# A transformer layer with ALiBi attention between two mixture-of-experts FFNs: the position bias as rows of q and k and narrow bf16 products

## What was changed

The bias is now made for blocks of 32 tokens. Between different blocks it comes from 42 rows of q and 42 of k, 7 blocks times three bf16 parts times two terms, which replace the 6 far rows. They are made on chip from iotas (`places`), three bf16 parts of the slopes (`slope_parts`, GpSimd), integer tables (`row_steps`, `row_integers`, VectorE) and 16 products of slope and step (`row_slope`, ScalarE, dense steps 8 to 23). 39 transfers from SBUF to SBUF (`bias_row`) put them into the three buffers of q and k, spread over the 31 blocks by `bias_rows`. Within a block of 32 it is added by four bf16 products (`near`) of 96 contraction rows (32 keys or queries times three parts) and 64 columns (2 heads times 32) for each unit. The integers of these are made at dense steps 6 and 11, the slopes at step 18. The identity in fp32r, the four 128x128x16 tables, their 32 high parts (ScalarE) and 32 low parts (VectorE, between blocks), and the far rows' trip through DRAM are gone.

```diff
+def bias_rows(n):
+    first = [0, 2, 4, 6, 8, 9, 10, 11, 12, 13] + [13 + (26 * j + 20) // 21 for j in range(1, 22)] + [13 * RING]
+    return range(first[n], first[n + 1])
@@ SyncE, between_blocks
-                if n == 0:
-                    sp.wait_ge(wu_lo_done, 1)
-                    sp.dma_start(far_v, far).then_inc(far_landed, 16)
...
-                    sp.dma_start(ks[i][FAR:FAR + 3, :, :], d_far[:, 0]).then_inc(rows_landed, 16)
-                    sp.dma_start(qs[i][FAR + 3:FAR + 6, :, :], d_far[:, 1]).then_inc(rows_landed, 16)
+                    sp.wait_ge(zero_done, 2 * RING)
+                    sp.wait_ge(ints_done, 8)
+                    sp.wait_ge(row_slopes_done, H)
+                for j in bias_rows(n):
+                    bias_row(j // 13, j % 13)
+            def bias_row(i, j):
+                if j == 12:
+                    sp.dma_start(ks[i][S1_ROWS:S2_ROWS, :, :], ones_rows[6:8]).then_inc(rows_landed[min(i, 1)], 16)
+                    return
+                part, to = j // 2 % 3, FAR + j // 2
+                q_to, k_to = [x[i][to:to + SPREAD * (LB - 1) + 1:SPREAD, :, :] for x in (qs, ks)]
+                if j < 6:
+                    if j % 2:
+                        sp.dma_start(k_to, row_slopes[LW * part + LB + 1:LW * part + 2 * LB + 1]).then_inc(rows_landed[min(i, 1)], 16)
+                    else:
+                        sp.dma_start(q_to, row_ints[0:LB, 0, None, :].broadcast_to([LB, H, N])).then_inc(rows_landed[min(i, 1)], 16)
...
@@ ScalarE, dense steps 8 to 23
-                    for j in (2 * (i - 8), 2 * (i - 8) + 1):
-                        near_high(j // H, j % H)
+                    row_slope(i - 8)
@@ VectorE
-            def near_low(i, h):
-                dve.wait_ge(near_hi_done, i * H + h + 1)
-                nc.vector.scalar_tensor_tensor(near_lo[i][:, h, :], dist_t_sb if i else dist_sb, slope8[:, h:h + 1],
-                                               near_hi[i][:, h, :].bitcast(F32), ALU.mult, ALU.subtract).then_inc(near_done, 1)
+            def near_integers(x):
+                if x == 0:
+                    nc.vector.tensor_scalar(in_tile[:, 0], at_tile[:, :, :], LW - 0.5, -1.0, ALU.is_lt, ALU.mult).then_inc(ints_done, 1)
+                else:
+                    nc.vector.tensor_scalar(in_tile[:, 1], at_tile[:, :, :], 0.0, None, ALU.is_ge).then_inc(ints_done, 1)
+                dve.wait_ge(ints_done, x + 4)
+                nc.vector.scalar_tensor_tensor(near_ints[:, x], at_near[:, :, :], 0.0, in_tile[:, x], ALU.min if x else ALU.max,
+                                               ALU.mult).then_inc(near_done, 1)
@@ dense steps
+                if i == 5:
+                    row_steps()
+                if i == 18:
+                    near_parts()
+                if i == 15:
+                    row_integers()
+                if i in (6, 11):
+                    near_integers((6, 11).index(i))
@@ TensorE, scores_1 (scores_2 in the same way, with near_hi[1], near_lo[1] and near(o, 1, kt, hp))
-                o = o[:, :].rearrange("p (h n) -> p h n", h=2)[:, :, qt * P:(qt + 1) * P]
-                nc.tensor.matmul(o, idn_r[:, :], near_hi[0][:, 2 * hp:2 * hp + 2, :], start=False, stop=False)
-                nc.tensor.matmul(o, idn_r[:, :], near_lo[0][:, 2 * hp:2 * hp + 2, :], start=False, stop=True).then_inc(s1_full, 1)
+                near(o, 0, qt, hp).then_inc(s1_full, 1)
+            def near(o, x, tile, hp):
+                o = o[:, :].rearrange("p (h n) -> p h n", h=2)
+                for a in range(LQ):
+                    at = tile * P + a * LW
+                    i = nc.tensor.matmul(o[:, :, at:at + LW], near_ints[:, x, a, :], near_slopes[:, 2 * hp:2 * hp + 2, :],
+                                         start=False, stop=(a == LQ - 1))
+                return i
```

More of the change, by code:

```diff
@@ L64 @@
 RING = 3
+LW = 32
+LB, LQ, LP = N // LW - 1, P // LW, 3 * LW
 CQ, CK, CV, CP, CR, CEND = 0, 128, 256, 384, 512, 520
@@ L114, in s1_early @@
     return range(first[n], first[n + 1]) if 16 <= n < 28 else range(0)
-def near_parts(n):
-    per = [2, 2, 2, 2, 1, 1] + [2] * 11
-    return range(sum(per[:n]), sum(per[:n + 1])) if n < len(per) else range(0)
+def bias_rows(n):
+    first = [0, 2, 4, 6, 8, 9, 10, 11, 12, 13] + [13 + (26 * j + 20) // 21 for j in range(1, 22)] + [13 * RING]
+    return range(first[n], first[n + 1])
 def macaron(nc, x, small_w, w1, v1, w2, ffn_bias, proj_b, slopes, ident, dist, dist_t, rope, expert_ids,
@@ L148, in macaron @@
         stage_up = stage[:, 0:E * 2 * F].rearrange("p (e f) -> p e f", e=E)
-        dist_sb, dist_t_sb = stage[:, E * 2 * F:E * 2 * F + P], stage[:, E * 2 * F + P:E * 2 * F + 2 * P]
-        far_v = stage[0:H, 0:2 * N].rearrange("p (s n) -> p s n", s=2)
+        dist_t_sb = stage[:, E * 2 * F + P:E * 2 * F + 2 * P]
         probs = stage[:, :].rearrange("p (g k h n) -> p g k h n", g=RING, k=TB, h=4)
-        near_hi = [sb(f"near_hi{i}", [P, H, P], F32R) for i in range(2)]
-        near_lo = [sb(f"near_lo{i}", [P, H, P], F32R) for i in range(2)]
+        at_row, at_diag = sb("at_row", [LP, N]), sb("at_diag", [LP, LW])
+        at_near, at_tile = sb("at_near", [LP, LQ, P]), sb("at_tile", [LP, LQ, P])
+        in_tile = sb("in_tile", [LP, 2, LQ, P])
+        side, side_at = sb("side", [LP, 1]), sb("side_at", [LP, 1])
+        row_step, row_ints = sb("row_step", [LP, N]), sb("row_ints", [LW, 2, N], BF16)
+        in_block = sb("in_block", [LW, N])
+        slope_part, slope_b = sb("slope_part", [LP, H]), sb("slope_b", [LP, H], BF16)
+        slope_rest = sb("slope_rest", [LP, H])
+        row_slopes = sb("row_slopes", [LP, H, N], BF16)
+        near_slopes, near_ints = sb("near_slopes", [LP, H, LW], BF16), sb("near_ints", [LP, 2, LQ, P], BF16)
         qk_rows = sb("qk_rows", [P, 2 * RING, H, N], BF16)
@@ L164, in macaron @@
         rope_sb = sb("rope_sb", [P, 2, N])
-        idn, idn_r = sb("idn", [P, P]), sb("idn_r", [P, P], F32R)
+        idn = sb("idn", [P, P])
         xbT = sb("xbT", [P, 4, GS * P], F32R)
@@ L170, in macaron @@
         lev = sb("lev", [P, 3, 2, N], BF16)
-        far_l = lev[0:H]
         xn2 = sb("xn2", [P, 2, TB, XW])
@@ L212, in macaron @@
         slope8 = sb("slope8", [P, H])
-        slope_col = sb("slope_col", [H, 1])
         ids = sb("ids", [P, 1, E])
@@ L262, in macaron @@
         yp = [nc.dram_tensor(f"yp{r}", (YP_ROWS, D), F32, kind="Internal").ap() for r in range(3)]
-        d_far = nc.dram_tensor("d_far", (3, 2, H, N), BF16, kind="Internal").ap()
         bank = [ctx.enter_context(nc.psum_tensor(f"bank{i}", [P, 512], F32)) for i in range(8)]
@@ L284, in macaron @@
         up_landed = sems("up_landed", E)
-        down_landed, far_landed, ids_landed = sem("down_landed"), sem("far_landed"), sem("ids_landed")
-        wu_hi_done, wu_lo_done, idn_r_done = sem("wu_hi_done"), sem("wu_lo_done"), sem("idn_r_done")
+        down_landed, ids_landed = sem("down_landed"), sem("ids_landed")
+        wu_hi_done, wu_lo_done = sem("wu_hi_done"), sem("wu_lo_done")
         tri_done, pool_const, vaug_done, pv_clean = sem("tri_done"), sem("pool_const"), sem("vaug_done"), sem("pv_clean")
         zero_done = sem("zero_done")
-        slope_done, near_hi_done, near_done, far_step = (sem(n) for n in (
-            "slope_done", "near_hi_done", "near_done", "far_step"))
-        far_out, rows_landed, bias_added, half_done = sem("far_out"), sem("rows_landed"), sem("bias_added"), sem("half_done")
+        slope_done, part_step, at_done, ints_done, near_done, row_slopes_done = (sem(n) for n in (
+            "slope_done", "part_step", "at_done", "ints_done", "near_done", "row_slopes_done"))
+        rows_landed, bias_added, half_done = sems("rows_landed", 2), sem("bias_added"), sem("half_done")
         LNS = ("f1", "at", "f2")
@@ L382, in _ @@
             sp.dma_start(slope8[:, :], slopes.partition_broadcast(P)).then_inc(const_landed, 16)
-            sp.dma_start(slope_col[:, :], slopes.rearrange("(h o) -> h o", o=1)).then_inc(const_landed, 16)
-            sp.dma_start(dist_sb, dist).then_inc(const_landed, 16)
             for e in range(3, E):
@@ L476, in between_blocks @@
                     stack_level(1, 2, 0)
+            def bias_row(i, j):
[10 more added lines that the diff above has]
+                else:
+                    if j % 2:
+                        sp.dma_start(k_to, row_ints[0:LB, 1, None, :].broadcast_to([LB, H, N])).then_inc(rows_landed[min(i, 1)], 16)
+                    else:
+                        sp.dma_start(q_to, row_slopes[LW * part:LW * part + LB]).then_inc(rows_landed[min(i, 1)], 16)
             def pairs(r, b):
@@ L634, in _, with places @@
             nc.gpsimd.tensor_scalar(tri8[:, :, :], tri8[:, :, :], 0.0, None, ALU.is_ge).then_inc(pool_const, 1)
+            def places():
+                for p in range(3):
+                    at = slice(LW * p, LW * p + LW)
```

(84 more changed lines are left out.)

## What the kernel has to compute

```python
q = q * cos + _rotate_half(q) * sin
k = k * cos + _rotate_half(k) * sin
attn = jnp.einsum('bhqd,bhkd->bhqk', q, k) * SCALE
diff = pos[None, :] - pos[:, None]
diff = jnp.where(diff > 0, 0.0, diff)
attn = attn + diff[None, :, :] * slopes[:, None, None] * MAX_BIAS
w = jax.nn.softmax(attn, axis=-1)
out = jnp.einsum('bhqk,bhkd->bhqd', w, v)
out = out.transpose(0, 2, 1, 3).reshape(B, N, C)
return out @ proj_w.T + proj_b
```

## The kernel as it stood

| what | value |
|---|---|
| time, median of 3 runs | 486.19 us (484.44 to 487.33) |
| the profiled execution | 481.25 us, span 479.0 us |
| TensorE busy, whole span | 429.0 us (90%) |
| VectorE, ScalarE, GpSimd busy | 310.2, 238.5, 236.7 us |
| TensorE busy, 60 to 80 us (dense) | 18.43 of 20 us |
| TensorE busy, 140 to 160 us (blocks) | 19.41 of 20 us |
| TensorE busy, 180 to 200 us | 13.40 of 20 us |
| TensorE busy, 240 to 280 us (attention) | 37.53 of 40 us |
| TensorE busy, 280 to 320 us (attention) | 39.37 of 40 us |
| VectorE, ScalarE busy, 280 to 320 us | 28.95, 23.83 us |
| DMA busy, 120 to 140 and 280 to 320 us | 0.30 and 0.18 of 16 engines |
| TensorE's granted clock, 240 to 360 us | 1.00 |

### Profiler output for the unedited kernel

One profiled execution on the slowest core, in us unless ns is written; L12 is line 12 of the kernel. 1 busy time (PEld: TensorE's weight loads), 2 busy tenths in 40 slices (PEclk: granted clock), 3 DMA queues, 4 the chain that ended last, 5 costly groups with the idle time before them and its releaser, 6 DMA issues.

```text
span 479.0 us, 10912 instructions
## 1 busy us (share of the span) xinstructions
PE 429.0 (90%) x3447; PEld 366.9 (77%) x3447; DVE 310.2 (65%) x935; ACT 238.5 (50%) x585; POOL 236.7 (49%) x321
## 2 busy tenths in 40 slices
PE   1999989989999898699999899999888999999990
PEld 0878878879899775487767677877657999989880
DVE  3766877868776583395959586856545574544662
ACT  3845543444443556255565647464664544444441
POOL 8367796545553314034445353524340766684441
PEclk9999999989999999899999999999998999999996
DMA  8981121214231111230211211110021222324522
GB/s 235 300 133 57 51 84 32 77 43 110 67 88 40 41 36 32 58 90 14 60 54 51 56 46 42 46 47 23 14 87 42 62 75 84 106 68 114 147 78 77
DMA packets 50633, 35.51 MB, mean 74 GB/s; under 512 B 5754, under 2 KB 47706, under 8 KB 50538
## 3 DMA queue, kind: packets, MB, share of 16 engines
q1 hardware_dynamic: 45140, 23.90, 20.1%
q0 software_dynamic: 4784, 10.54, 6.5%
q10 hardware_dynamic: 656, 0.40, 0.4%
HBM read 15.37 MB, written 13.01 MB: 59 GB/s over the span
## 4 chain that ended last, share of the span: by engine, by line
PE 36%; issue 11%; POOL 9%; DMA 5%; ACT 5%; DVE 4%; SPq 2%; ACTq 1%; POOLq 0%; DVEq 0%
POOL yp L540 6%; PE bank L1590 5%; PE bank L1629 4%; PE bank L1614 4%; PE bank L1494 3%; PE bank L1593 3%; PE bank L1594 2%; PE bank L1617 2%; PE bank L1618 2%; DMA qk_rows<-wd 2%; PE bank L1476 2%; PE bank L1487 1%; PE bank L1478 1%; PE bank L1477 1%; ACTq L874 1%
## 5 line engine op out<-in xcount | busy, mean ns | idle before, releaser
L540 POOL DMA_INDIRECT yp<-scr,dest x77 | 76.7, 997 | 88.3 <-ACT scr L774 79.4
L1267 DVE TENSOR_REDUCE nm<-bank 128x2 f32<-128x512 f32 x128 | 84.1, 686 | 43.5 <-PE bank L1594 41.5
L881 ACT ACTIVATE stage<-bank 128x512 f32<-128x512 f32 x128 | 74.1, 596 | 70.3 <-PE bank L1618 63.1
L1494 PE MATMUL bank<-wd,scr 128*128 (+1 forms) x462 | 65.2, 278 | 1.3 <-ACT scr L767 1.3
L1158 DVE TENSOR_TENSOR scr<-bank,scr 128x352 f32<-128x352 f32 x77 | 40.3, 523 | 39.4 <-ACT scr L787 36.0
L767 ACT ACTIVATE scr<-bank 96x128 f32<-96x128 f32 x77 | 21.0, 273 | 86.0 <-DVE scr L1141 83.6
L1476 PE MATMUL bank<-wu,xbT 128*128 x154 | 56.8, 369 | 6.1 <-DVE scr L1158 3.4
L1494 PEld LDWEIGHTS bank<-wd,scr 128*128 128x128 f32 (+1 forms) x462 | 58.2, 193 | 1.9 <-issue 1.7
L1590 PE MATMUL bank<-qk_rows 126*128 126x256 bf16 x256 | 50.8, 280 | 5.0 <-DMA qk_rows<-lev 4.3
L1614 PE MATMUL bank<-qk_rows 128*128 128x256 bf16 x256 | 50.0, 277 | 4.5 <-DMA qk_rows<-wd 3.8
L1478 PE MATMUL bank<-wu,xbT 128*128 x154 | 50.4, 327 | 0.0
(11 more groups left out here) (218 smaller groups left out, 949.8 us busy)
## 6 DMA issues: line engine op xcount, KB each, us to landing
qk_rows<-lev SPq DMA_DIRECT2D x96, 64.0 KB
scr<-xs SPq DMA_DIRECT2D x77, 64.5 KB, 1.8
stage<-yp SPq DMA_DIRECT2D x8, 256.0 KB, 4.7
scr<-yp SPq DMA_DIRECT2D x6, 256.0 KB, 3.0
stage<-in_w SPq DMA_DIRECT2D x8, 176.0 KB, 4.2
stage<-in_v SPq DMA_DIRECT2D x8, 176.0 KB, 4.8
xs<-qk_rows SPq DMA_DIRECT2D x3, 451.5 KB, 10.9
yp<-scr,dest POOLq DMA_INDIRECT x77
```

What stands on the lines that cost most here:

```text
L540: nc.gpsimd.indirect_dma_start(out=yp[PHASE[n]][:, :], out_offset=bass.IndirectOffsetOnAxis(ap=dest[:, n:n + 1], axis=0), in_=ysb[:, n % Y ...
L881: nc.scalar.activation(probs[:, g % RING, kt, 2 * (hp % 2):2 * (hp % 2) + 2, :], psS2[(b * 16 + j) % 3][:, :].rearrange("p (h n) -> p h n" ...
L1267: nc.vector.tensor_reduce(nm[:, qt, 2 * hp:2 * hp + 2], psS1[i % 2][:, :].rearrange("p (h n) -> p h n", h=2), AX.X, ALU.max, negate=True). ...
L1494: i = nc.tensor.matmul(ph[n % len(ph)][:, 3 * P:4 * P], hTs[0:w, n % 2, k * P:(k + 1) * P], wd[0:w, bass.ds(experts[n], 1), k, :].rearrang ...
```

## Measured

| | before | after |
|---|---|---|
| time, median of 42 runs | 483.1 us (479.88 to 487.33) | 480.61 us (476.72 to 485.1) |
| profiled execution, span | 479.0 us | 476.7 us |
| TensorE busy | 429.0 us | 408.9 us |
| VectorE busy | 310.2 us | 301.9 us |
| TensorE's granted clock, mean | 0.98 | 0.967 |

What follows compares the result with a forecast made beforehand. TensorE was taken to set the pace between about 163 and 360 us, with VectorE's maxima and ScalarE's exponential limiting the gain. Sum: 486 - 11 - 2 + 1 = 474 us, range 464 to 484.

Steps and rivals of the forecast that it cites:

- the charge for the row transfers: SyncE's queue: 39 row transfers take about 24 us of issuing, beside block loads six ahead; charged 1 us.
- The saving in a unit: Score units on TensorE: four narrow products take 0.11 to 0.16 us, saving 0.07 to 0.12 us a unit.
- The rival: Every small product exposes its weight load, about 0.10 us: 208 units 35 us longer, 521 us; chance of slower 0.10.
- The share of it that is paid: From 197 us on, 55% of 15 to 25 us, some 11 us, as VectorE's maxima and ScalarE's exponential also limit.
- The 2 us for the units before 197 us: Score units before 197 us, which end in a wait for batch 2's rows, were to give 2 us.

Runs made afterwards that it cites:

- the halved maximum: The changed kernel with the row maximum taken only over the 128 columns of the query's own tile: 477.5 us, 0.9842 of before.

## Afterwards

### Why the prediction was wrong

The forecast was 474 us: 12 us under the 486 us that three executions of the kernel before had given, and 9 us under the 483.1 us of all its executions. The kernel took 480.6 us, a gain of 2.5 us. In short, the shorter unit is worth some 10 us, and a stack of q and k that arrives late takes 7 us of them.

**The main cause: the charge for the row transfers.** The prediction added up the issue time of the 39 transfers that put the new bias rows into q and k (36 from SBUF, and 3, of rows of ones, from DRAM) on SyncE's queue (24 us, at 0.6 us each), noted that block loads are six ahead, and charged 1 us in all. This is the step that failed. The same queue, in order, also issues the stacks of q and k of batch 0, which the first score unit needs and which are not six ahead. An issue of a row transfer took 0.73 to 0.86 us, and one or two of them stood before each of the stack pairs, so that the last pair left at 124.2 instead of 117.2 us. TensorE, which runs in order and had FFN blocks behind that unit, stood still for 5.2 us and then ran at the low level of its clock (granted clock 0.50 from 126 to 130 us; a unit took 0.64 instead of 0.34 us). It came to the attention 5.45 us late. With nothing changed but the blocks at which the later transfers are issued, the kernel took 473.5 us, 7.1 us less. The number of transfers and their bytes were not at fault.

The Trainium skill, "DMA: Bandwidth & Descriptors", section "Issuing engines are not separate DMA queues", calls the sequencer's time for starting a DMA usually small beside the DMA itself. Here the trace shows 0.8 us for the issue of a 56 KB transfer, and 3.1 us for the last stack transfer (124.91 us to the score unit at 128.05); but five row transfers in front of the last four stack pairs, 4.1 us of issue, lie on the way to it, and it is this time that cost.

**The saving in a unit was right, and a little better than forecast.** 0.07 to 0.12 us were forecast, from narrow products 24 ns apart in another line; 0.13 us were measured (0.34 against 0.47), the narrow ones 28 ns apart. The rival, that each of them exposes a weight load of 0.1 us, did not come true. The Trainium skill, "TensorE: Matmul & The Clock Gate", section "LDWEIGHTS (loading the stationary operand)", gives columns / 1.2 ns for a load, by which an estimate for 128 columns is 107 ns; the trace agrees for these bf16 loads (100 ns) and shows that they overlap, since the products follow each other 28 ns apart.

**The share of it that is paid was put too high.** The prediction took 55% of the saving, because VectorE's maxima (686 ns each, two banks) would hold TensorE up. In the profile after, the 160 units of five batches gained 5.5 of 20.8 us, a quarter. With the transfers moved they gained 8.2 us (112.6 us instead of 120.8), which is 39%. That is 0.051 us a unit, just what the prediction's middle gives (55% of 0.095 us): too small a saving times too large a share. It is therefore in part luck that this kernel, at 473.5 us, lies on the forecast of 474 us.

Two things take the rest. First, TensorE stands longer between the units. Over these five batches its listed waits are 4.2 us before and 10.0 us with the transfers moved. Of these, 2.9 us end with a maximum, where none did before, and 5.0 us end with ScalarE's copies, where 1.9 did. The wait for the maxima's rows on their way by DMA hardly changed (2.3 and 2.1 us). Timeline of TensorE with the transfers moved, 259 to 285.5 us:

```profile
264.44 0.61 PE L1471 MATMUL bank<-wsm,scr 128*128 128x8 f32 x4 [0.45 <-ACT scr L793]
266.08 0.39 PE L1687 MATMUL bank<-qk_rows 128*128 128x256 bf16 x2 [1.03 <-DMA qk_rows<-wd]
...
276.87 0.39 PE L1657 MATMUL bank<-qk_rows 126*128 126x256 bf16 x2 [0.52 <-DVE nm L1325]
...
284.67 0.39 PE L1673 MATMUL bank<-idn,nm 128*16 128x128 f32 x2 [0.26 <-DVE nm L1325]
```

The first is the router waiting for ScalarE's copy, the second waits for the maxima's rows, the last two for the maxima. From one transpose of maxima to the next (261.24 to 284.67 us), starts that lie further apart than the work before them needs add up to some 3.8 of 23.4 us; for the same batch before it is some 2.0 of 25.3 us. So the maxima do hold TensorE up, as the prediction said, but not alone. A maximum shortened to 421 ns brought only 3.1 us in the change, where the waits for the maxima went, those for ScalarE's copies grew, and the clock dropped more often. In the kernel before it brought 2.6 us.

Second, the granted clock is lower. Its mean over the span is 0.962 in the executions of the change (0.949 to 0.974) and 0.979 before (0.972 to 0.984). As its levels are 0.50 and 1.00, this gives an estimate of 36 us at the low level instead of 20 us. The stall for the late stack isn't the whole of it, since with the transfers moved the mean is still 0.963. Between 216 and 340 us the clock drops not at all in the profile before, twice in the profile after, and four times with the halved maximum; each drop follows stands of TensorE at the turn of a batch. With products of no use put into these stands, on top of the moved transfers and the halved maximum, the drops were gone. That kernel took 464.3 us, against 470.2 us without them, though TensorE had more to do; by the ratios to the kernel before, the difference is 2.4 us. The link is not a strict one: at the same turn of a batch, stands of 0.44 and 0.96 us were followed by a drop in the change, and stands of 0.19 and 1.23 us before, or of 0.45 and 1.03 us with the transfers moved, were not. The Trainium skill, "TensorE: Matmul & The Clock Gate", section "A second HAM failure mode: psum-queue depth-cycling", describes a kernel whose short idles between groups let the clock swing; the traces here agree in part, with a mean clock of 0.64 to 0.73 in the 4 us after some of the stands.

**The 2 us for the units before 197 us were not there.** From the first exponential unit to the transpose of batch 2's maxima it took 52.65 us before and 52.37 us after: TensorE waits there for batch 2's rows in both.

**What carries the remaining gain.** With the transfers moved and the narrow products made twice, so that a unit took 0.46 us again, the kernel took 483.8 us, no less than before (ratio 1.0032, interval 1.0002 to 1.0062). So the shorter unit, with what it does to the clock, is worth some 10 us, and the late stack took 7 us of them.

Open: what the lower clock costs the change itself, since no run filled its stands, and why one stand is followed by a drop and another of the same size is not. Of the 20.8 us that the units of the five batches could give, the 8.2 us that were paid and the longer waits do not account for all.

### What to carry to other kernels

Before transfers are added to a queue, list what stands behind them in it and how early each of those is, stretch by stretch: slack of one kind of transfer (loads six blocks ahead) says nothing of another. Price an issue by its shape, from a row of the same shape: here 0.8 us a row transfer, where 0.6 us was taken from another shape. And when an engine gets shorter work, write down each wait at the turns that stays as it is or grows, and compare the granted clock over all executions: on TensorE a part of the saving can come back as clock.

### What was not expected of the hardware

The issue of a DMA on SyncE's queue took 0.34 us for 128 rows of 129 elements (64.5 KB), about 0.6 us for a stack transfer of 64 KB, and 0.73 to 0.86 us for 7 rows (56 KB), so it does not go by bytes. Some stands of TensorE at the turn of a batch, 1.2 to 2.0 us in all, were followed by 4 us at a mean clock of 0.64 to 0.73, and others of the same size were not. 12 products with no use, of about 0.11 us each, in every such turn left no drop there, and the kernel was 5.9 us faster (2.4 us by the ratios to the kernel before).
